# Moving the energy projection into the first stage through DRAM, computing the mean by TensorE, and reordering one VectorE step of the attention loop, in an eight-core attention and feed-forward kernel

## The chip, the cores and the metric

The kernel runs on all 8 cores of one Trainium2 chip. Each core takes one half (2048 tokens, "own") of one of four sequences and recomputes what it needs of the other half, so the cores exchange nothing. The metric is the device time in microseconds of the slowest core; lower is better.

## The reference

With 4 sequences of 4096 tokens and width 1024, and a hidden width of 3072:

```python
def attn(x, W_spin, b_spin, W_global, W_J, beta):
    s = einsum('bni,oi->bno', x, W_spin) + b_spin
    mean_field = mean(s, axis=1, keepdims=True)
    global_influence = einsum('bmd,od->bmo', mean_field, W_global)
    energy_fields = einsum('bnd,od->bno', s, W_J)
    scores = einsum('bnd,bmd->bnm', energy_fields, s) / sqrt(1024)
    local_field = einsum('bnm,bmd->bnd', softmax(scores), s)
    return tanh(beta * (s + global_influence + local_field))

def ffn(x, w_gate, w_up, w_down):        # int weights / 127
    return (silu(x @ wg.T) * (x @ wu.T)) @ wd.T

x = x + layernorm(attn(layernorm(x)))
x = x + layernorm(ffn(layernorm(x)))
```

## The kernel before

Semaphores are set by hand, and each engine executes its instructions in the order in which the Python code emits them. A `block.tensor`, `block.vector`, `block.gpsimd` or `block.sync` call appends to one engine's list at once; what goes to ScalarE is collected by `s_add` and appended in the same order. `st`, `sv` and `ss` count finished work of TensorE, VectorE and ScalarE. A wait holds up everything behind it on its engine.

Stage A (L271 to L290) runs over 32 token tiles of 128 tokens: 16 own ones, then 16 of the other half. For tile k, VectorE takes the LayerNorm statistics (`pa_stats`, L177 to L181), ScalarE the square root (L188), VectorE the reciprocal and the normalised bf16 tile `xn_bf` (`pa_apply`, L201, L206). ScalarE's queue issues a DMA transpose to `xnT_sb` (`pa_xntr`, L223), TensorE multiplies by W_spin (`pa_mm`: 2 bias matmuls of L243 and 16 of L247), ScalarE casts the sum to `s_tok` (`pa_bias`, L258) and issues a second transpose into `s_FM` (`pa_stra`, L268). `s_tok` holds s with tokens on partitions, `s_FM` the same with features on partitions; both stay in SBUF. The loop at iteration k emits stats(k), apply(k-1), xntr(k-1), bias(k-2), stra(k-2), mm(k-1) in this order. The small buffers have two slots each. On ScalarE this makes the repeating order sqrt(k), xntr(k-1), bias(k-2), stra(k-2).

Stage B (L292 to L409) starts when all of stage A is over. GpSimd loads W_J and W_global with a cast to bf16 (L317, L320). 32 groups of 8 matmuls each (L343, `m` over 8 feature blocks, `tb` over 4 blocks of 512 own tokens) make `energyT`, which stays in SBUF; VectorE copies each group out of PSUM (L353, four slots). After every fourth group it also sums a feature block of `s_FM` (L357) for the mean. Then a chain of small steps makes the global term `g_bc`: 16 matmuls (L375), a copy (L385), two broadcasts (L393, L402).

Stage C (L411 to L664) runs over 16 own query tiles `qt`, each with 4 quarters `qi` of 1024 keys. A quarter is 16 matmuls into one of three PSUM slots (`c_scq`, L443), a maximum (L462) and a bias (L466) on VectorE (`c_fvq`), an exponential on ScalarE (L487, `c_fexp`), and a DMA transpose to `PT_sb` (L506, `c_fptr`). After quarter 3 a correction factor `cfac` (L532, L536, L546) rescales the four transposed quarters (L561), and 64 matmuls (L593) multiply them by `s_tok` into `ps_pv2`. Then come `fv4` (L615, L620) and `fv5` (L642 to L647) on VectorE with a tanh (L633) between them on ScalarE, and a DMA of the tile to DRAM (L654). Emission around one query tile is: quarters 2 and 3 of qt, `cfac`, scq(qt+1, 0), rescale, fvq(qt+1, 0), the 64 matmuls, exp and transpose of (qt+1, 0), all of quarter 1 of qt+1, then fv4, tanh, fv5 of qt.

After that come a second LayerNorm (875 to 960 us of the span) and the feed-forward stages; the change adds to them only two waits.

Of the kernel before, what the change touches and what calls it, by code (L numbers as in the profile page):

```python
# [15 lines left out]
P = 128  # L16
# [19 lines left out]
def build_program():  # L36
# [13 lines left out]
    attn_d = nc.dram_tensor("attn_sc", [T, D], BF16, kind="ExternalOutput").ap()  # L50
    x1_d = nc.dram_tensor("x1_sc", [T, D], F32, kind="ExternalOutput").ap()

    ctx = ExitStack()
    with ctx:
# [220 lines left out]
        for k in range(NT_ALL + 2):
            if k < NT_ALL:
                pa_stats(k)
            if 1 <= k < NT_ALL + 1:
                pa_apply(k - 1)
                pa_xntr(k - 1)  # L280
            if 2 <= k:
                pa_bias(k - 2)
                pa_stra(k - 2)
            if 1 <= k < NT_ALL + 1:
                pa_mm(k - 1)
                if (k - 1) % 2 == 1:
# [20 lines left out]
        ps_e = eB(nc.psum_tensor("ps_e", [P, 4, 512], F32))  # L307

        pa_done_st = rec[("mm", NT_ALL - 1)]

        def pb_gp(gp):
            gp.wait_ge(sv.h, sv_pa_done)
# [4 lines left out]
            gp.dma_start(out=wjT_sb[:],  # L317
                         in_=wjT_d.rearrange("(j p) d -> p j d", p=P)
                         ).then_inc(dwB.h, 16)
# [4 lines left out]
        dwB.n += 16  # L324
        dwC.n += 16

        mf_raw = eB(nc.sbuf_tensor("mf_raw", [P, KC], F32))
        for m in range(KC):
            for tb in range(4):
                slot = (m * 4 + tb) % 4  # L330
                prev = rec.get(("e_evac", m * 4 + tb - 4), 0)

                def fte(t, m=m, tb=tb, slot=slot, prev=prev):
                    if m == 0 and tb == 0:
                        t.wait_ge(dwB.h, 16)
                        t.wait_ge(sv.h, max(sv_pa_done, sv_ones))
                        t.wait_ge(ss.h, ss_pa_done)
                        for s_, v_ in pa_tr_done:
                            t.wait_ge(s_.h, v_)
                    if prev:  # L340
                        t.wait_ge(sv.h, prev)
                    for j in range(KC):
                        i = t.matmul(ps_e[:, slot, :],  # L343
                                     wjT_sb[:, j, m * P:(m + 1) * P],
                                     s_FM[:, j, tb * 512:(tb + 1) * 512],
                                     start=(j == 0), stop=(j == KC - 1))
                    vinc(st, i)
                block.tensor(fte)
                rec[("e_mm", m * 4 + tb)] = st.n

                def fve(v, m=m, tb=tb, slot=slot):
                    v.wait_ge(st.h, rec[("e_mm", m * 4 + tb)])
                    i = v.tensor_copy(out=energyT[:, m, tb * 512:(tb + 1) * 512],  # L353
                                      in_=ps_e[:, slot, :])
                    vinc(sv, i)
                    if tb == 3:
                        i = v.reduce_sum(out=mf_raw[:, m:m + 1],  # L357
                                         in_=s_FM[:, m, :], axis=AX.X)
                        vinc(sv, i)
                block.vector(fve)  # L360
                rec[("e_evac", m * 4 + tb)] = sv.n

        def pb_v1(v):
            v.wait_ge(sv.h, rec[("e_evac", KC * 4 - 1)])
            i = v.tensor_scalar_mul(out=mfT_bf[:], in0=mf_raw[:], scalar1=1.0 / N)
            vinc(sv, i)
        block.vector(pb_v1)
        sv_mfT = sv.n

        def pb_t3(t):  # L370
            t.wait_ge(sv.h, sv_mfT)
            t.wait_ge(dwC.h, 16)
            for nb in range(2):
# [33 lines left out]
        sv_gbc = rec[("gbe", 1)]  # L407
        sv_energy = sv_gbc
        ctxB.close()  # L409
# [15 lines left out]
        attn_wb = eC(nc.sbuf_tensor("attn_wb", [P, 2, D], BF16))  # L425
        st6c = eC(nc.sbuf_tensor("st6c", [P, 12], F32))
        ps_q = eC(nc.psum_tensor("ps_q", [P, 3, 1024], F32))
        ps_pv2 = eC(nc.psum_tensor("ps_pv2", [P, 1024], F32))
        ptx = [dtp[0], dtp[1], dts[0], dts[1]]

        def c_scq(qt, qi):
# [4 lines left out]
            def ftsq(t, qt=qt, qi=qi, slot=slot, w_slot=w_slot):  # L436
                if qt == 0 and qi == 0:
                    t.wait_ge(sv.h, sv_energy)
                if w_slot:
                    t.wait_ge(ss.h, w_slot)  # L440
                for half in range(2):
                    for j in range(KC):
                        i = t.matmul(  # L443
                            ps_q[:, slot, half * 512:(half + 1) * 512],
                            energyT[:, j, qt * P:(qt + 1) * P],
                            s_FM[:, j, qi * 1024 + half * 512:
# [217 lines left out]
        ctxC.close()  # L664
        ctxBC.close()
        ctxA.close()
# [36 lines left out]
        def l2_chunk(c):  # L703
# [6 lines left out]
            def f(sync, c=c, sem=sem, w0=w0, w1=w1, w2=w2, first=first):  # L710
                sync.wait_ge(w0[0].h, w0[1])
                sync.wait_ge(w1[0].h, w1[1])
                if first:
                    sync.wait_ge(st.h, pc_done["st"])
                    sync.wait_ge(sv.h, pc_done["sv"])
                    sync.wait_ge(ss.h, pc_done["ss"])
                    for s_, v_ in pc_done["tr"]:
                        sync.wait_ge(s_.h, v_)
# [276 lines left out]
        for t_i in range(NT_OWN):  # L995
# [62 lines left out]
            def fod(sync, t_i=t_i, par=par):  # L1058
# [76 lines left out]
```

## Time and profile before

| | us |
|---|---|
| median of 2 timed runs | 1558.78 |
| the two runs | 1509.42, 1608.14 |
| the profiled execution | 1505.95 |
| its slowest core (core 0), first to last instruction | 1504.4 |
| the other seven cores | 1485.9 to 1501.7 |
| TensorE busy on core 0 | 1191.0 (79%) |
| VectorE / ScalarE / GpSimd busy | 528.3 / 222.5 / 48.8 |

Stages on core 0, cut at the first and the last matmul of each: stage A's matmuls 29 to 217 us, stage B 217 to 316, stage C 316 to 875, second LayerNorm 875 to 960, feed-forward 960 to 1504. Times of the trace are counted from the first instruction of the core. PE is TensorE's matmuls, PEld its weight loads, DVE VectorE, ACT ScalarE, POOL GpSimd, SP SyncE; a name with q (ACTq) is the engine's sequencer issuing a DMA.

### The profile page before, as it was taken

How to read it: one execution, taken by the hardware profiler on the slowest of the kernel's cores; microseconds unless marked ns; L12 is line 12 of the kernel's file. 1: busy time of each engine (PE TensorE's matmuls, PEld its weight loads, DVE VectorE, ACT ScalarE, POOL GpSimd, SP SyncE). 2: the span in 40 equal slices, each digit the busy share in tenths (PEclk: the TensorE clock that was granted, in tenths of full speed). 3: DMA queues.
4: the chain of work that ended last, by engine and by line, in shares of the span. 5: the costliest groups of instructions: out<-in, count | busy, mean ns of one | idle time of the engine just before them, and what ended most of it. 6: DMA issues, size and time to landing. Idle time of an engine off the chain costs nothing.

```text
span 1504.4 us, 14357 instructions; the slowest of 8 cores (1485.9 to 1504.4 us)
## 1 busy us (share of the span) xinstructions
PE 1191.0 (79%) x5202; PEld 511.8 (34%) x5202; DVE 528.3 (35%) x867; ACT 222.5 (15%) x359; POOL 48.8 (3%) x60
## 2 busy tenths in 40 slices
PE   2777866978888888888788720059999999999997
PEld 0222222423333333333333310024444444444443
DVE  2434314933333333333333237712112212223434
ACT  0222210011111111212211110011111111110000
POOL 0000000000000000000000000010111111000000
PEclk9999897989999999999999875579999999999999
DMA  7879746011222211211221157773463646313232
GB/s 154 182 170 208 157 87 105 0 29 36 41 36 36 36 35 36 42 42 35 43 42 36 36 188 239 222 107 34 42 84 31 83 43 81 32 57 103 94 112 84
DMA packets 226421, 122.61 MB, mean 81 GB/s; under 512 B 203824, under 2 KB 203824, under 8 KB 226352
## 3 DMA queue, kind: packets, MB, share of 16 engines
q10 hardware_dynamic: 156672, 50.35, 16.8%
q0 software_dynamic: 56208, 25.17, 13.9%
q1 hardware_dynamic: 13472, 46.17, 9.7%
q8 instruction: 42, 0.69, 0.2%
q14 instruction: 27, 0.22, 0.1%
HBM read 88.12 MB, written 20.97 MB: 73 GB/s over the span
## 4 chain that ended last, share of the span: by engine, by line
PE 65%; DMA 10%; DVE 9%; ACT 7%; ACTq 6%; issue 3%; DVEq 0%; SPq 0%; POOL 0%; POOLq 0%
PE ps_pv L593 17%; PE ps_g L902 11%; PE ps_d L1006 11%; PE ps_u L913 11%; PE ps_s L247 5%; PE ps_q L443 5%; DMA xnT_sb<-xn_bf 4%; ACT P_sb L487 4%; PE ps_e L343 4%; ACTq L506 4%; DVE qm L462 3%; DMA xn2T<-xn_bf 2%; DMA xs<-x 1%; ACTq L268 1%; ACT attn_wb L633 1%
## 5 line engine op out<-in xcount | busy, mean ns | idle before, releaser
L593 PE MATMUL ps_pv<-s_tok,PT_sb 128*128 128x512 bf16 x1024 | 253.0, 413 | 82.8 <-DVE PT_sb L561 82.8
L902 PE MATMUL ps_g<-xn2T,wg_sb 128*128 128x512 bf16 x768 | 172.3, 383 | 119.4 <-DMA wu_sb<-wuT 119.4
L443 PE MATMUL ps_q<-s_FM,energyT 128*128 128x512 bf16 x1024 | 225.9, 382 | 0.9 <-DVE g_bc L402 0.9
L593 PEld LDWEIGHTS ps_pv<-s_tok,PT_sb 128*128 128x128 bf16 x1024 | 105.8, 104 | 229.9 <-issue 129.5
L913 PE MATMUL ps_u<-xn2T,wu_sb 128*128 128x512 bf16 x768 | 169.7, 379 | 0.0
L1006 PE MATMUL ps_d<-wdT_sb,h_act 128*128 128x512 bf16 x768 | 165.9, 379 | 1.0 <-DVE h_act L936 1.0
L462 DVE TENSOR_REDUCE qm<-ps_q 128x1 f32<-128x1024 f32 x64 | 78.0, 1218 | 251.5 <-PE ps_q L443 250.7
L936 DVE SCALAR_TENSOR_TENSOR h_act<-silu_b,ps_u 128x512 bf16<-128x512 f32 x96 | 66.0, 687 | 283.0 <-PE ps_u L913 283.0
L902 PEld LDWEIGHTS ps_g<-xn2T,wg_sb 128*128 128x128 bf16 x768 | 75.7, 99 | 212.2 <-issue 123.4
L443 PEld LDWEIGHTS ps_q<-s_FM,energyT 128*128 128x128 bf16 x1024 | 100.8, 98 | 123.7 <-issue 4.5
L487 ACT ACTIVATE P_sb<-ps_q,biasq,c_inv 128x1024 bf16<-128x1024 f32 x64 | 77.1, 1205 | 383.4 <-DVE biasq L466 357.8
L247 PE MATMUL ps_s<-wspT_sb,xnT_sb 128*128 128x512 bf16 x512 | 129.9, 399 | 0.0
L1006 PEld LDWEIGHTS ps_d<-wdT_sb,h_act 128*128 128x128 bf16 x768 | 75.1, 98 | 91.9 <-issue 1.5
L913 PEld LDWEIGHTS ps_u<-xn2T,wu_sb 128*128 128x128 bf16 x768 | 75.2, 98 | 90.6
L927 ACT ACTIVATE silu_b<-ps_g 128x512 f32<-128x512 f32 x96 | 57.3, 597 | 270.0 <-DVE h_act L936 154.8
L243 PE MATMUL ps_s<-b_row,ones_row 1*128 1x512 bf16 x64 | 25.8, 404 | 67.7 <-DMA xnT_sb<-xn_bf 60.5
L343 PE MATMUL ps_e<-s_FM,wjT_sb 128*128 128x512 bf16 x256 | 59.1, 391 | 24.6 <-DMA wjT_sb<-wjT 24.0
L247 PEld LDWEIGHTS ps_s<-wspT_sb,xnT_sb 128*128 128x128 bf16 x512 | 46.4, 101 | 66.2 <-issue 24.5
L863 POOL DMA_DIRECT2D wg_sb<-wgT x24 | 21.1, 878 | 1035.3 <-DMA xn2T<-xn_bf 763.6
L561 DVE TENSOR_SCALAR PT_sb<-PT_sb,cfac 128x1024 bf16<-128x1024 bf16 x64 | 28.2, 483 | 68.1 <-ACT cfac L546 64.9
L258 ACT CAST s_tok<-ps_s 128x1024 bf16<-128x1024 f32 x32 | 32.4, 1012 | 116.2 <-PE ps_s L247 116.2
L343 PEld LDWEIGHTS ps_e<-s_FM,wjT_sb 128*128 128x128 bf16 x256 | 25.0, 100 | 58.7 <-issue 31.7
(69 smaller groups left out, 478.1 us busy)
## 6 DMA issues: line engine op xcount, KB each, us to landing
xs<-x SPq DMA_DIRECT2D x16, 1024.0 KB, 6.0
xs<-x SPq DMA_DIRECT2D x4, 2048.0 KB, 13.3
x_sc<-x_buf ACTq DMA_DIRECT2D x16, 512.0 KB, 3.7
xs<-x_sc SPq DMA_DIRECT2D x16, 512.0 KB, 4.9
out<-out_b SPq DMA_DIRECT2D x16, 512.0 KB, 5.7
wg_sb<-wgT POOLq DMA_DIRECT2D x24, 256.0 KB, 4.3
wu_sb<-wuT POOLq DMA_DIRECT2D x24, 256.0 KB, 5.3
wdT_sb<-wdT POOLq DMA_DIRECT2D x4, 1536.0 KB, 13.3
```

The lines of the kernel that those rows point to most:

```text
L247: i = t.matmul(ps_s[:, par, nb * 512:(nb + 1) * 512], xnT_sb[:, par, j * P:(j + 1) * P], wspT_sb[:, j, nb * 512:(nb + 1) * 512], start=Fal ...
L343: i = t.matmul(ps_e[:, slot, :], wjT_sb[:, j, m * P:(m + 1) * P], s_FM[:, j, tb * 512:(tb + 1) * 512], start=(j == 0), stop=(j == KC - 1))
L443: i = t.matmul(ps_q[:, slot, half * 512:(half + 1) * 512], energyT[:, j, qt * P:(qt + 1) * P], s_FM[:, j, qi * 1024 + half * 512: qi * 102 ...
L462: i = v.reduce_max(out=qm4[:, cp, qi:qi + 1], in_=ps_q[:, slot, :], axis=AX.X)
L487: s.activation(out=P_sb[:, qi * 1024:(qi + 1) * 1024], in_=ps_q[:, slot, :], func=AF.Exp, bias=biasq[:, cp, qi:qi + 1], scale=c_inv32[:], ...
L506: s.dma_start_transpose(out=PT_sb[:, par, qi * 1024:(qi + 1) * 1024] .rearrange("p (j q) -> p j q", j=8), in_=P_sb[:, qi * 1024:(qi + 1) * ...
L593: i = t.matmul(ps_pv2[:, nb * 512:(nb + 1) * 512], PT_sb[:, par, cb * P:(cb + 1) * P], s_tok[:, cb, nb * 512:(nb + 1) * 512], start=(cb == ...
L902: i = t.matmul(ps_g[:, tb, :], wg_sb[:, par, j, :], xn2T[:, j, tb * 512:(tb + 1) * 512], start=(j == 0), stop=(j == KC - 1))
L913: i = t.matmul(ps_u[:, tb, :], wu_sb[:, par, j, :], xn2T[:, j, tb * 512:(tb + 1) * 512], start=(j == 0), stop=(j == KC - 1))
L927: s.activation(out=silu_b[:, tb % 2, :], in_=ps_g[:, tb, :], func=AF.Silu).then_inc(ss.h, 1)
L936: i = v.scalar_tensor_tensor(out=h_act[:, hb, tb * 512:(tb + 1) * 512], in0=silu_b[:, tb % 2, :], scalar=INV127, in1=ps_u[:, tb, :], op0=A ...
L1006: i = t.matmul(ps_d[:, par, nb * 512:(nb + 1) * 512], h_act[:, cb, t_i * P:(t_i + 1) * P], wdT_sb[:, cb, nb * 512:(nb + 1) * 512], start=( ...
```

## The change

Four things are done together.

- `energyT` is gone from SBUF. The 32 energy groups are emitted inside stage A's loop, at the end of iteration k, as soon as the four tiles of a token block have been transposed and while fewer than 2(k-3) groups have been emitted. By that rule iterations 5, 9, 13 and 17 emit four groups each and iterations 6, 7, 10, 11, 14, 15, 18 and 19 two each. PSUM has two slots for them. VectorE copies a group to one of two halves of `e_stage`, and GpSimd's queue writes that to DRAM (`e_sc`) in rows of 256 bytes. W_J is loaded at the start, behind W_spin on the same queue.
- Stage B keeps only the load of W_global and the global term. The mean is no longer a VectorE sum over `s_FM` but 64 matmuls of a column of ones with `s_tok`, a scaling, 8 matmuls of one column that turn the row into a column, and a copy.
- Stage C reads its energy tile from `ebuf`, two slots of 256 KB, loaded by SyncE: tiles 0 and 1 after the global term, tile qt+2 after quarter 3 of tile qt.
- In stage C quarter 1 of qt+1 is emitted in the next turn of the loop, which puts it behind fv4, tanh and fv5 of qt. The order of TensorE's list stays as it was; on VectorE and ScalarE quarter 1 changes places with fv4, tanh and fv5.

```diff
+            gp.dma_start(out=wjT_sb[:],
+                         in_=wjT_d.rearrange("(j p) d -> p j d", p=P)
+                         ).then_inc(dwB.h, 16)
...
+        eq_groups = [(m, tb) for tb in range(4) for m in range(KC)]
...
+            def fte(t, m=m, tb=tb, slot=slot, gi=gi):
+                if gi == 0:
+                    t.wait_ge(dwB.h, 16)
+                w4 = rec[("stra4", tb)]
+                t.wait_ge(dts[0].h, w4[0])
+                t.wait_ge(dts[1].h, w4[1])
+                if gi >= 2:
+                    t.wait_ge(sv.h, rec[("e_evac", gi - 2)])
+                for j in range(KC):
+                    i = t.matmul(ps_e[:, slot, :],
+                                 wjT_sb[:, j, m * P:(m + 1) * P],
+                                 s_FM[:, j, tb * 512:(tb + 1) * 512],
+                                 start=(j == 0), stop=(j == KC - 1))
...
+            def fve(v, m=m, tb=tb, slot=slot, gi=gi, w_wr=w_wr):
+                v.wait_ge(st.h, rec[("e_mm", gi)])
+                if w_wr:
+                    v.wait_ge(w_wr[0].h, w_wr[1])
+                i = v.tensor_copy(out=e_stage[:, slot, :], in_=ps_e[:, slot, :])
...
+            def fgw(gp, m=m, tb=tb, slot=slot, gi=gi, sem=sem):
+                gp.wait_ge(sv.h, rec[("e_evac", gi)])
+                gp.dma_start(
+                    out=e_sc_w[:, 4 * tb:4 * tb + 4, m, :],
+                    in_=e_stage[:, slot, :].rearrange("p (a t) -> p a t", a=4)
+                    ).then_inc(sem.h, 16)
...
+            while (eg_state["i"] < len(eq_groups)
+                   and ("stra", 4 * eq_groups[eg_state["i"]][1] + 3) in rec
+                   and eg_state["i"] < max(0, (k - 3)) * 2):
+                emit_energy_group()
...
-                        i = v.reduce_sum(out=mf_raw[:, m:m + 1],
-                                         in_=s_FM[:, m, :], axis=AX.X)
...
+        def pb_t1(t):
+            t.wait_ge(ss.h, ss_pa_done)
+            t.wait_ge(sv.h, max(sv_pa_done, sv_e_done, sv_ones))
+            for nb in range(2):
+                for k in range(NT_ALL):
+                    i = t.matmul(ps_m[0:1, nb * 512:(nb + 1) * 512],
+                                 ones_col[:], s_tok[:, k, nb * 512:(nb + 1) * 512],
...
         c_quarter(0, 0)
-        c_quarter(0, 1)
         for qt in range(NT_OWN):
...
-            for qi in (2, 3):
+            for qi in (1, 2, 3):
                 c_quarter(qt, qi)
+
+            if qt + 2 < NT_OWN:
+                e_load(qt + 2)
...
                 c_fexp(qt + 1, 0)
                 c_fptr(qt + 1, 0)
-                c_scq(qt + 1, 1)
-                c_fvq(qt + 1, 1)
-                c_fexp(qt + 1, 1)
-                c_fptr(qt + 1, 1)
```

## Rows read from the trace of the kernel before

**Rows 1.** Stages of core 0: length, busy time per engine, granted TensorE clock, DMA share, GB/s

```profile
29.00:217.00 188.00, 148.38 (x576) 52.20 (x575) 68.72 (x143) 40.63 (x61) 0.00 (x0) 0.95 0.74 158
217.00:316.00 99.00, 66.19 (x275) 27.08 (x276) 57.52 (x44) 0.29 (x1) 1.79 (x2) 0.83 0.30 46
316.00:875.00 559.00, 476.16 (x2048) 206.49 (x2046) 186.61 (x347) 104.71 (x160) 0.00 (x0) 0.93 0.19 38
```

**Rows 2.** The page's costliest groups: busy us, mean ns, idle before and its releaser

```profile
L593 PE MATMUL ps_pv<-s_tok,PT_sb 128*128 128x512 bf16 x1024 | 253.0, 413 | 82.8 <-DVE PT_sb L561 82.8
...
L443 PE MATMUL ps_q<-s_FM,energyT 128*128 128x512 bf16 x1024 | 225.9, 382 | 0.9 <-DVE g_bc L402 0.9
...
L243 PE MATMUL ps_s<-b_row,ones_row 1*128 1x512 bf16 x64 | 25.8, 404 | 67.7 <-DMA xnT_sb<-xn_bf 60.5
L343 PE MATMUL ps_e<-s_FM,wjT_sb 128*128 128x512 bf16 x256 | 59.1, 391 | 24.6 <-DMA wjT_sb<-wjT 24.0
```

**Rows 3.** Timeline (start us, us, instruction) of stage A's ScalarE-to-TensorE loop

```profile
134.63 1.01 ACT L258 CAST s_tok<-ps_s 128x1024 bf16<-128x1024 f32 x1 [3.65 <-PE ps_s L247]
...
137.19 1.25 ACTq L223 DMA_TRANSPOSE xnT_sb<-xn_bf  x1
...
140.61 0.37 PE L243 MATMUL ps_s<-b_row,ones_row 1*128 1x512 bf16 x1 [1.77 <-DMA xnT_sb<-xn_bf]
```

**Rows 4.** The same timeline, VectorE's statistics and normalisation

```profile
138.53 0.69 DVE L177 BATCH_NORM_STATS2 st<-xs 128x6 f32<-128x512 f32 x1
...
139.92 0.21 DVE L181 BATCH_NORM_AGGREGATE mvb<-st 128x2 f32<-128x12 f32 x1
...
141.76 0.17 DVE L201 RECIPROCAL rsig<-sqv 128x1 f32<-128x1 f32 x1 [1.64 <-ACT sqv L188]
...
142.11 0.81 DVE L206 TENSOR_SCALAR xn_bf<-xs,mvb,rsig 128x1024 bf16<-128x1024 f32 x1 [0.18 <-DVE rsig L201]
```

**Rows 5.** Timeline, TensorE: first bias matmul of tile 4, then tile 31

```profile
54.56 0.37 PE L243 MATMUL ps_s<-b_row,ones_row 1*128 1x512 bf16 x1 [1.75 <-DMA xnT_sb<-xn_bf]
...
211.83 0.37 PE L243 MATMUL ps_s<-b_row,ones_row 1*128 1x512 bf16 x1 [1.67 <-DMA xnT_sb<-xn_bf]
...
214.28 1.90 PE L247 MATMUL ps_s<-wspT_sb,xnT_sb 128*128 128x512 bf16 x8
```

**Rows 6.** Timeline of stage B: its load, and the starts of its parts

```profile
220.95 0.91 POOL L317 DMA_DIRECT2D wjT_sb<-wjT  x1 [217.86 <-DMA s_FM<-s_tok]
...
240.19 21.93 PE L343 MATMUL ps_e<-s_FM,wjT_sb 128*128 128x512 bf16 x88 [24.01 <-DMA wjT_sb<-wjT]
...
305.52 5.91 PE L375 MATMUL ps_m<-wglT_sb,mfT_bf 128*1 128x512 bf16 x16 [5.65 <-DVE mfT_bf L365]
...
315.73 19.73 PE L443 MATMUL ps_q<-s_FM,energyT 128*128 128x512 bf16 x80 [0.94 <-DVE g_bc L402]
```

**Rows 7.** DMA issues: size, then us from issue to landing

```profile
wjT_sb<-wjT POOLq DMA_DIRECT2D x1, 2048.0 KB, 18.5
...
wg_sb<-wgT POOLq DMA_DIRECT2D x24, 256.0 KB, 4.3
```

**Rows 8.** Timeline of stage C, one turn between two query tiles

```profile
526.64 13.98 PE L443 MATMUL ps_q<-s_FM,energyT 128*128 128x512 bf16 x64
530.36 1.23 DVE L462 TENSOR_REDUCE qm<-ps_q 128x1 f32<-128x1024 f32 x1 [15.83 <-PE ps_q L443]
...
531.87 1.28 DVE L615 SCALAR_TENSOR_TENSOR tmp<-ps_pv,rinv,g_bc 128x1024 f32<-128x1024 f32 x1
...
537.59 1.20 DVE L462 TENSOR_REDUCE qm<-ps_q 128x1 f32<-128x1024 f32 x1
...
539.20 1.21 ACT L487 ACTIVATE P_sb<-ps_q,biasq,c_inv 128x1024 bf16<-128x1024 f32 x1 [3.23 <-DVE biasq L466]
...
542.03 1.20 ACT L487 ACTIVATE P_sb<-ps_q,biasq,c_inv 128x1024 bf16<-128x1024 f32 x1 [1.53 <-issue]
...
545.75 15.63 PE L593 MATMUL ps_pv<-s_tok,PT_sb 128*128 128x512 bf16 x64 [5.13 <-DVE PT_sb L561]
```

More of the change, by code:

```diff
@@ L273, in pa_stra, with emit_energy_group @@
             rec[("stra", k)] = (sem, sem.n)
+            if k % 4 == 3:
+                rec[("stra4", k // 4)] = (dts[0].n, dts[1].n)
+        e_sc_w = e_d.rearrange("n p j t -> p n j t")
+        eq_groups = [(m, tb) for tb in range(4) for m in range(KC)]
+        eg_state = {"i": 0}
+        def emit_energy_group():
+            gi = eg_state["i"]
+            m, tb = eq_groups[gi]
+            eg_state["i"] = gi + 1
+            slot = gi % 2
+            w_wr = rec.get(("e_wr", gi - 2), 0)
+            def fte(t, m=m, tb=tb, slot=slot, gi=gi):
[11 more added lines that the diff above has]
+                                 start=(j == 0), stop=(j == KC - 1))
+                vinc(st, i)
+            block.tensor(fte)
+            rec[("e_mm", gi)] = st.n
+            def fve(v, m=m, tb=tb, slot=slot, gi=gi, w_wr=w_wr):
[3 more added lines that the diff above has]
+                i = v.tensor_copy(out=e_stage[:, slot, :], in_=ps_e[:, slot, :])
+                vinc(sv, i)
+            block.vector(fve)
+            rec[("e_evac", gi)] = sv.n
+            sem = deG[gi % 2]
+            def fgw(gp, m=m, tb=tb, slot=slot, gi=gi, sem=sem):
[4 more added lines that the diff above has]
+                    ).then_inc(sem.h, 16)
+            block.gpsimd(fgw)
+            sem.n += 16
+            rec[("e_wr", gi)] = (sem, sem.n)
+            if (m, tb) == (KC - 1, tb):
+                rec[("e_tb", tb)] = (deG[0].n, deG[1].n)
         for k in range(NT_ALL + 2):
@@ L289, in build_program @@
                         emit_xchunk(c2)
+            while (eg_state["i"] < len(eq_groups)
+                   and ("stra", 4 * eq_groups[eg_state["i"]][1] + 3) in rec
+                   and eg_state["i"] < max(0, (k - 3)) * 2):
+                emit_energy_group()
+        while eg_state["i"] < len(eq_groups):
+            emit_energy_group()
         s_flush()
@@ L323, in build_program @@
         block.gpsimd(pb_gp)
-        dwB.n += 16
         dwC.n += 16
[L327 to L356, printed above, removed]
-                        i = v.reduce_sum(out=mf_raw[:, m:m + 1],
-                                         in_=s_FM[:, m, :], axis=AX.X)
-                        vinc(sv, i)
-                block.vector(fve)
-                rec[("e_evac", m * 4 + tb)] = sv.n
@@ new lines, in pb_t1 @@
+        def pb_t1(t):
[5 more added lines that the diff above has]
+                                 ones_col[:], s_tok[:, k, nb * 512:(nb + 1) * 512],
+                                 start=(k == 0), stop=(k == NT_ALL - 1))
+            vinc(st, i)
+        block.tensor(pb_t1)
+        st_mf = st.n
@@ L363, in pb_v1, with pb_t2 @@
         def pb_v1(v):
-            v.wait_ge(sv.h, rec[("e_evac", KC * 4 - 1)])
-            i = v.tensor_scalar_mul(out=mfT_bf[:], in0=mf_raw[:], scalar1=1.0 / N)
+            v.wait_ge(st.h, st_mf)
+            i = v.tensor_scalar_mul(out=mf_bf[:], in0=ps_m[0:1, :],
+                                    scalar1=1.0 / N)
             vinc(sv, i)
         block.vector(pb_v1)
+        sv_mf = sv.n
+        def pb_t2(t):
+            t.wait_ge(sv.h, sv_mf)
+            for j in range(KC):
+                i = t.matmul(ps_m2[:, j:j + 1], mf_bf[0:1, j * P:(j + 1) * P],
+                             ones_col[0:1, 0:1], start=True, stop=True)
+            vinc(st, i)
@@ L368, in build_program, with pb_v2 @@
+        block.tensor(pb_t2)
+        st_mfT = st.n
+        def pb_v2(v):
+            v.wait_ge(st.h, st_mfT)
+            i = v.tensor_copy(out=mfT_bf[:], in_=ps_m2[:, 0:KC])
+            vinc(sv, i)
+        block.vector(pb_v2)
         sv_mfT = sv.n
@@ L371, in pb_t3 @@
             t.wait_ge(sv.h, sv_mfT)
-            t.wait_ge(dwC.h, 16)
+            t.wait_ge(dwC.h, dwC.n)
             for nb in range(2):
@@ L426, in build_program @@
         st6c = eC(nc.sbuf_tensor("st6c", [P, 12], F32))
+        ebuf = eC(nc.sbuf_tensor("ebuf", [P, 2, KC, P], BF16))
         ps_q = eC(nc.psum_tensor("ps_q", [P, 3, 1024], F32))
@@ L429, in build_program, with e_load, f @@
         ptx = [dtp[0], dtp[1], dts[0], dts[1]]
+        def e_load(qt):
+            sem = deL[qt % 2]
+            tbw = rec[("e_tb", qt // 4)]
+            w_sc = rec.get(("scq", qt - 2, 3), 0)
+            def f(sync, qt=qt, sem=sem, tbw=tbw, w_sc=w_sc):
+                sync.wait_ge(deG[0].h, tbw[0])
+                sync.wait_ge(deG[1].h, tbw[1])
+                if qt <= 1:
+                    sync.wait_ge(sv.h, sv_gbc)
+                    sync.wait_ge(ss.h, ss_pa_done)
+                    sync.wait_ge(st.h, rec[("gb", 1)])
+                    for s_, v_ in pa_tr_done:
+                        sync.wait_ge(s_.h, v_)
+                    sync.wait_ge(deG[0].h, deG[0].n)
+                    sync.wait_ge(deG[1].h, deG[1].n)
+                if w_sc:
+                    sync.wait_ge(st.h, w_sc)
+                sync.dma_start(out=ebuf[:, qt % 2], in_=e_d[qt]
+                               ).then_inc(sem.h, 16)
+            block.sync(f)
+            sem.n += 16
+            rec[("e_ld", qt)] = (sem, sem.n)
+        e_load(0)
+        e_load(1)
         def c_scq(qt, qi):
@@ L436, in ftsq @@
             def ftsq(t, qt=qt, qi=qi, slot=slot, w_slot=w_slot):
-                if qt == 0 and qi == 0:
-                    t.wait_ge(sv.h, sv_energy)
+                if qi == 0:
+                    w = rec[("e_ld", qt)]
+                    t.wait_ge(w[0].h, w[1])
+                    if qt == 0:
+                        t.wait_ge(sv.h, sv_gbc)
                 if w_slot:
@@ L444, in ftsq @@
                             ps_q[:, slot, half * 512:(half + 1) * 512],
-                            energyT[:, j, qt * P:(qt + 1) * P],
+                            ebuf[:, qt % 2, j, :],
                             s_FM[:, j, qi * 1024 + half * 512:
```

32 lines of the change are left out of this document (17 added, 15 removed).

## The prediction

> **What bounds the kernel now.** I read the stage windows first. TensorE is busy 148.4 of 188 us in stage A, 66.2 of 99 in stage B and 476.2 of 559 in stage C [rows 1], so it sets the time everywhere, but with gaps, and each stage has a gap of its own. The page's costliest groups name them [rows 2]: 82.8 us before the probability-times-value matmuls, waiting for the rescale on VectorE; 67.7 us before stage A's bias matmuls, 60.5 of them on the transposed tile `xnT_sb`; 24.0 us before the energy matmuls, for the load of W_J.
>
> The timeline then shows what closes stage A's loop. ScalarE casts a tile (134.63), issues two transposes, the second of which is the next `xnT_sb` (137.19), and TensorE can go on at 140.61, 3.42 us after that issue [rows 3]. VectorE isn't in this loop: it normalises a tile while TensorE works on an earlier one. From tile 4 (54.56) to tile 31 (211.83) there are 27 tiles in 157.3 us, 5.82 each, while a tile's own matmuls take 216.18 - 211.83 = 4.35 [rows 5]. So 1.47 us per tile is gap and slow clock.
>
> **Stage A after.** Three edits meet here. The 32 energy groups cost TensorE what they did: 59.1 us before, with a slow start of some 2 us in it [rows 2], hence 57.1, or 1.78 a group.
>
> The important part is where the copies out of PSUM stand. VectorE's list becomes stats(k), apply(k-1), copies of iteration k, stats(k+1), apply(k). The last copy waits for the last energy group, which on TensorE stands behind mm(k-1). Queued behind the copy are stats(k+1) and apply(k); for apply(k) waits the transpose of tile k, and for that mm(k), TensorE's next work. So after each iteration with groups TensorE stands still for a whole round trip:
>
> - matmul end to VectorE start 0.23 (526.64 + 13.98/4 = 530.13 against 530.36 [rows 8]);
> - the copy, 0.69 by the nearest row, the statistics of 512 columns;
> - statistics and aggregation 139.92 + 0.21 - 138.53 = 1.60;
> - reciprocal to start of the normalisation 0.35, normalisation 0.81 [rows 4], 0.1 to the issue;
> - transpose until the matmul starts 3.42 [rows 3].
>
> That is 7.2 us. The square roots that it needs are ready, for sqrt(k) was queued an iteration earlier. The emission rule puts groups into 12 iterations, so 12 x 7.2 = 86.4 us. Iterations 8, 12 and 16 have no groups, and VectorE runs ahead in them.
>
> Each such gap also costs clock. In stage C a gap of about 5 us precedes the 64 matmuls of a query tile, and these average 413 ns against 382 of the scores, which follow without a gap [rows 2]: 31 ns x 64 = 2.0 us lost per gap at the lower level (1.2 GHz instead of 2.4). 12 x 2.0 = 24.0. Bounds: 0 if the clock stays up, and at most all of it down.
>
> Where an iteration emits four groups, the copy of the fourth also waits until the write of the second has landed. That copy ends 0.92 after its group, the write lands 0.1 + 4.3 later, by the nearest GpSimd DMA, 256 KB [rows 7]; without the wait the fourth copy would start 2 x 1.78 + 0.23 = 3.8 after the same point. 5.3 - 3.8 = 1.5, four times: 6. The lower bound is 0; at twice the landing time it would be (9.6 - 3.8) x 4 = 23. The traces have no DMA write of 256-byte rows. The Trainium skill has figures for it in "DMA: Bandwidth & Descriptors": "Anatomy of one DMA" gives some 2.0 us plus bytes/436e3, an estimate of 2.3 us for these 128 KB, by which the term of 6 would be 0; "Specifications" says that pieces under 512 bytes are read, modified and written, which speaks against this layout. No row here shows either.
>
> W_J's 2 MB (bf16) now arrive in the first microseconds, beside W_spin and the first x tiles, where DMA is what the first matmul waits for. The load took 18.5 us when issued with W_global's [rows 7]. Between 0 and 18.5 I take half, 9, since the first transpose shares the engines and needn't wait for the whole.
>
> The 16 tiles in question no longer pay their old 1.47: -23.6. Stage A together: 86.4 + 57.1 + 24.0 + 6 + 9 - 23.6 = +158.9 us.
>
> **Stage B after.** Before, 315.73 - 216.18 = 99.6 us pass from the last matmul of stage A to the first score [rows 5, 6]. Now the load of W_global is alone, issued at the same point: 220.95 - 216.18 = 4.8 us after the end, and by W_J's row usable 240.19 - 220.95 = 19.2 us later, so at 24.0. Beside it runs the mean: cast of the last tile 1.0, 64 matmuls at 13.98/64 = 0.218 us, that is 14.0, a scaling of 1024 columns 1.2 (as the maximum over as many), then 8 tiny matmuls and a copy, some 2. That is about 19, and is hidden under the load; if the load came in no time it would be what counts, 5 us earlier. The rest of the chain is unchanged, 315.73 - 305.52 = 10.2 [rows 6]. New and exposed is the first load of `ebuf`, 256 KB, issued only after the global term: 4.3 by the row of that size plus 0.1 [rows 7]. 24.0 + 10.2 + 4.4 = 38.6, so -61.0. The 8 sums over `s_FM` on VectorE vanish with the energy groups.
>
> **Stage C after.** Count from the end P of the value matmuls (526.64 here) [rows 8]. Before, VectorE takes quarter 1's maximum at P+3.7, when its scores are done, then fv4 from 531.87, waits for tanh, does fv5 and reaches quarter 2's maximum at 537.59, though its scores were done at P+7.0. Its exponential starts at 539.20, P+12.6, and the next value matmuls at 545.75, P+19.1, 6.55 after it. After the change fv4 starts at P+0.2 and lasts with tanh and fv5 537.59 - 531.87 = 5.7. Quarter 1's maximum starts at P+5.9, its exponential 539.20 - 537.59 = 1.6 later, at P+7.55. Exponentials follow each other at 542.03 - 539.20 = 2.83, so quarter 2's is at P+10.4. Quarter 3's then is at P+13.2; its maximum, with scores done at P+10.5, is ready by P+12.3. Value matmuls: 10.4 + 6.55 = P+16.9. TensorE's own work of 13.98 still lies under that. Gain 19.1 - 16.9 = 2.2 us, on 15 turns: -32.7. The loads of the later `ebuf` tiles are issued nearly a whole turn (34 us) before they are needed, against 4.3 to land; without this cover each would cost its 4.3.
>
> **Sum.** 158.9 - 61.0 - 32.7 = +65.2 us against the profiled execution's 1505.95: **1571 us**, 4.3% slower. The 1558.78 shown is the median of 1509.42 and 1608.14, of which the profile matches the lower; I compare with that level.
>
> **The rivals.**
>
> *The gaps swallow the groups (faster).* Stage A has 188 - 148.4 = 39.6 us without matmuls. If VectorE's queued copies didn't delay the next tile, the 12 round trips with their clock, 110.4 us, and the write waits, 6, fall away: 65.2 - 116.4 = -51, 1455 us. It decides where a round trip with its clock falls from 9.2 to under 9.2 - 65.2/12 = 3.8 us. Against it: the transpose alone is 3.42 and can't be issued before the copy. Chance 0.06.
>
> *Half a round trip.* If part of the 7.2 is hidden (stats finished early), say 3.6 a time, 43 us fewer: 1528. Chance 0.08.
>
> *Stage C gains nothing*, because another chain (transposes, ScalarE's issues) holds the value matmuls at P+19: 1571 + 33 = 1604. Chance 0.1. Its mirror: the shorter gap of 2.9 us keeps the clock up, 15 x 2.0 = 30 more: 1541. Chance 0.14.
>
> *The clock stays low through the 16 tiles.* The work of four tiles and eight groups is 4 x 4.35 + 8 x 1.78 = 31.6 us at full clock, so 126.6 for the four blocks; doubling it instead of losing 24 adds 102.6: 1674. For it speaks that TensorE would work only about half the time. Against it: the value matmuls recover after their gap. Chance 0.07.
>
> *Writes of 256-byte rows take twice as long*, the rule named above: 23 instead of 6: 1588. And if the transposes, which share the DMA engines with these writes, took half as long again (5.1 for 3.42), 12 times: +20, 1591. Chance 0.15 together.
>
> **How the numbers follow.** The forecast itself has 0.4. From 1530 (mirror case, start-up at 0, some stall hidden) to 1630 (transposes later, stage C without gain, start-up at 18.5) about 8 in 10. A measurement of this kernel can tell some 2% from no change, so 1476 to 1536 counts as the same. Slower: the forecast and all rivals above 1536, 0.83. Same: half a round trip and a part of the mirror, 0.11. Faster: 0.06.
>
> **What would show it.** In the changed profile: gaps of about 7 us before bias matmuls of tiles 5, 6, 7, 9, 10, 11 and so on, put down to the transpose, with stats and normalisation right behind a copy; tile 31 ending near 375 us; first score some 39 us later; idle before the value matmuls about 2.9 us a turn instead of 5.1. Wrong would be: no gap behind the copies, a lower clock in the whole of stage A, or the wait before the value matmuls unchanged.

## The result, and the profile after

| | before | after |
|---|---|---|
| median, us | 1509.98 (10 runs) | 1569.86 (11 runs) |
| ratio, 95% interval | | 1.0421 (1.0395 to 1.0447) |
| profiled execution, span of the slowest core | 1504.4 | 1568.4 |

The change makes the kernel 4.2% slower; 4.3% was forecast. Some executions of either kernel are slower for reasons of their own, with a lower clock on four or more of the cores; they are in the medians, and the ratio leaves them out. The total hides two misses of opposite sign. The next table has the stages of the profiled executions, each the mean over the 8 cores: first matmul; stage A up to the end of tile 31's matmuls; stage B up to the first score; stage C up to the last value matmul; the second LayerNorm; the feed-forward part, from its first to its last matmul. On core 0 of the kernel before, that first matmul stands at 994 us of the span and not at the 960 given above as the cut. The lower rows are the kernels of the experiments.

| kernel | first matmul | A | B | C | LN2 | feed-forward | median of runs |
|---|---|---|---|---|---|---|---|
| before | 30.5 | 184.6 | 96.1 | 557.0 | 117.9 | 500.5 | 1510 |
| after | 36.6 | 357.2 | 32.9 | 502.8 | 119.5 | 500.4 | 1569.9 |
| c_only | 30.5 | 184.5 | 97.4 | 500.5 | 120.2 | 500.3 | 1450.8 |
| c_back | 36.8 | 354.6 | 34.5 | 557.4 | 122.1 | 500.3 | 1622.4 |
| xs_wait | 33.2 | 333.8 | 32.9 | 503.3 | 118.6 | 500.2 | 1544.2 |
| defer1 | 36.9 | 237.3 | 33.2 | 502.8 | 117.7 | 500.7 | 1454.3 |
| gap_c1 | 29.9 | 187.9 | 96.3 | 540.0 | 116.7 | 500.4 | 1496.4 |
| gap_c2 | 29.4 | 187.1 | 97.5 | 552.6 | 119.1 | 500.2 | 1504.1 |
| late_wj | 29.8 | 373.4 | 32.9 | 503.2 | 119.7 | 500.5 | 1579.4 |
| spread | 30.2 | 220.1 | 34.6 | 502.4 | 119.4 | 500.4 | 1430.1 |
| spread_early | 36.4 | 203.3 | 35.1 | 502.5 | 121.2 | 500.5 | 1420.1 |
| spread_xs | 33.2 | 212.2 | 34.9 | 502.3 | 120.2 | 500.2 | 1423.5 |

Start and stage A together rise by 6.1 + 172.6 = 178.7 us (158.9 forecast), stage B falls by 63.2 (61.0), stage C by 54.2 (32.7).

The page's costliest groups of the changed kernel (busy us, mean ns, idle before and its releaser) are to be read against [rows 2]:

```profile
L678 PE MATMUL ps_pv<-s_tok,PT_sb 128*128 128x512 bf16 x1024 | 235.0, 392 | 49.1 <-DVE PT_sb L646 49.1
...
L252 PE MATMUL ps_s<-b_row,ones_row 1*128 1x512 bf16 x64 | 29.0, 453 | 170.0 <-DMA xnT_sb<-xn_bf 168.6
...
L256 PE MATMUL ps_s<-wspT_sb,xnT_sb 128*128 128x512 bf16 x512 | 147.3, 440 | 0.0
...
L306 PE MATMUL ps_e<-s_FM,wjT_sb 128*128 128x512 bf16 x256 | 57.2, 379 | 0.6 <-DMA s_FM<-s_tok 0.6
```

The wait for the transposed tile has grown from 60.5 to 168.6 us (both hold the wait for the very first matmul, 28.9 and 37.6 us), the wait for the rescale has shrunk from 82.8 to 49.1, and the energy matmuls cost TensorE what they did (57.2 for 59.1). The energy groups themselves wait for next to nothing. What they do to their neighbours is the matter.

One gap of stage A in the timeline of the changed kernel (start us, us, instruction, idle before it), from the last group of an iteration to the next tile:

```profile
94.64 1.67 PE L306 MATMUL ps_e<-s_FM,wjT_sb 128*128 128x512 bf16 x7
...
96.49 0.69 DVE L318 CAST e_stage<-ps_e 128x512 bf16<-128x512 f32 x1 [1.04 <-PE ps_e L306]
97.10 0.68 DVE L186 BATCH_NORM_STATS2 st<-xs 128x6 f32<-128x512 f32 x1
...
98.92 0.81 DVE L215 TENSOR_SCALAR xn_bf<-xs,mvb,rsig 128x1024 bf16<-128x1024 f32 x1 [0.18 <-DVE rsig L210]
...
99.86 1.23 ACTq L232 DMA_TRANSPOSE xnT_sb<-xn_bf  x1
...
103.21 0.58 PE L252 MATMUL ps_s<-b_row,ones_row 1*128 1x512 bf16 x1 [6.89 <-DMA xnT_sb<-xn_bf]
```

This is the forecast chain step by step: matmuls end at 96.3, copy, statistics, normalisation, transpose, and TensorE starts again 6.9 us after it stopped. But the next such gap is longer:

```profile
115.52 0.81 DVE L215 TENSOR_SCALAR xn_bf<-xs,mvb,rsig 128x1024 bf16<-128x1024 f32 x1 [0.18 <-DVE rsig L210]
...
116.41 29.58 SPq L168 DMA_DIRECT2D xs<-x  x2
116.47 1.23 ACTq L232 DMA_TRANSPOSE xnT_sb<-xn_bf  x1
...
124.32 0.58 PE L252 MATMUL ps_s<-b_row,ones_row 1*128 1x512 bf16 x1 [11.40 <-DMA xnT_sb<-xn_bf]
```

Two things were released by one normalisation: the transpose, and SyncE's load of the next x chunk (1 MB) into the buffer that it had read. The row merges two such loads; the first is issued at 116.41, the transpose at 116.47, and the matmul starts 7.85 us after the transpose's issue instead of 3.35. The 12 gaps of this core, the slowest (core 3), are 11.92, 6.89, 11.40, 11.40, 6.85, 10.75, 10.78, 7.03, 10.56, 10.79, 7.01 and 10.84 us: four of 6.95 on the mean and eight of 11.06, together 116.2.

One turn of stage C after the change, against [rows 8]:

```profile
637.34 13.97 PE L678 MATMUL ps_pv<-s_tok,PT_sb 128*128 128x512 bf16 x64 [2.84 <-DVE PT_sb L646]
...
651.14 13.98 PE L526 MATMUL ps_q<-s_FM,ebuf 128*128 128x512 bf16 x64
651.48 1.28 DVE L696 SCALAR_TENSOR_TENSOR tmp<-ps_pv,rinv,g_bc 128x1024 f32<-128x1024 f32 x1 [10.68 <-PE ps_pv L678]
...
657.01 1.20 DVE L545 TENSOR_REDUCE qm<-ps_q 128x1 f32<-128x1024 f32 x1
...
661.43 1.20 ACT L570 ACTIVATE P_sb<-ps_q,biasq,c_inv 128x1024 bf16<-128x1024 f32 x1 [1.52 <-issue]
...
667.95 13.97 PE L678 MATMUL ps_pv<-s_tok,PT_sb 128*128 128x512 bf16 x64 [2.83 <-DVE PT_sb L646]
```

From P = 651.14, quarter 1's maximum stands at P+5.9, quarter 2's exponential at P+10.3, the value matmuls at P+16.8: within 0.1 us of the forecast. What wasn't in the forecast's sum is the length of the value matmuls: 64 of them take 13.97 us now, 15.63 in [rows 8]. They start at the full 2.4 GHz after a gap of 2.84 us, where they started at 1.2 GHz after 5.13. Not every turn gained this. On this core ten of the 16 turns take 13.97 us; the first, the last and four between them, two of these after gaps of 2.83 and 2.85 us, still take 15.4 to 16.7. The mean is 392 ns here and 384 on core 0, where 14 turns take 13.97, against 413.

### The profile page after: what moved, and what is told of

It reads as the page before. It is cut to its first block, busy times and chain, and to the rows that moved or that the text cites. A ratio compares the mean times of both kernels' runs of the same rounds, so it can differ in the third digit from the quotient of the medians.

```text
span 1568.4 us, 14760 instructions; the slowest of 8 cores (1549.0 to 1568.4 us)
## 1 busy us (share of the span) xinstructions
PE 1204.3 (77%) x5274; PEld 516.8 (33%) x5274; DVE 494.8 (32%) x860; ACT 222.5 (14%) x359; POOL 72.9 (5%) x92
## 4 chain that ended last, share of the span: by engine, by line
PE 60%; DMA 13%; DVE 11%; ACT 6%; ACTq 5%; issue 4%; DVEq 0%; SPq 0%; POOL 0%; POOLq 0%
PE ps_pv L678 15%; PE ps_g L984 11%; PE ps_d L1088 11%; PE ps_u L995 11%; PE ps_s L256 7%; DMA xnT_sb<-xn_bf 7%; ACT P_sb L570 4%; ACTq L589 4%; PE ps_e L306 3%; DMA xn2T<-xn_bf 2%; PE ps_s L252 1%; DVE tmp L696 1%; DMA xs<-x 1%; DVE tmp L701 1%; DVE qm L545 1%
## 5 line engine op out<-in xcount | busy, mean ns | idle before, releaser
L678 PE MATMUL ps_pv<-s_tok,PT_sb 128*128 128x512 bf16 x1024 | 235.0, 392 | 49.1 <-DVE PT_sb L646 49.1
L526 PE MATMUL ps_q<-s_FM,ebuf 128*128 128x512 bf16 x1024 | 226.0, 382 | 4.1 <-DMA ebuf<-e_sc 4.1
L678 PEld LDWEIGHTS ps_pv<-s_tok,PT_sb 128*128 128x128 bf16 x1024 | 101.6, 100 | 182.5 <-issue 71.8
L252 PE MATMUL ps_s<-b_row,ones_row 1*128 1x512 bf16 x64 | 29.0, 453 | 170.0 <-DMA xnT_sb<-xn_bf 168.6
L256 PE MATMUL ps_s<-wspT_sb,xnT_sb 128*128 128x512 bf16 x512 | 147.3, 440 | 0.0
L526 PEld LDWEIGHTS ps_q<-s_FM,ebuf 128*128 128x128 bf16 x1024 | 100.8, 98 | 126.7 <-issue 7.5
L318 DVE CAST e_stage<-ps_e 128x512 bf16<-128x512 f32 x32 | 22.1, 692 | 203.7 <-PE ps_e L306 194.2
L696 DVE SCALAR_TENSOR_TENSOR tmp<-ps_pv,rinv,g_bc 128x1024 f32<-128x1024 f32 x16 | 20.5, 1284 | 184.1 <-PE ps_pv L678 184.1
L256 PEld LDWEIGHTS ps_s<-wspT_sb,xnT_sb 128*128 128x128 bf16 x512 | 50.3, 109 | 79.9 <-issue 46.3
L252 PEld LDWEIGHTS ps_s<-b_row,ones_row 1*128 1x128 bf16 x64 | 6.0, 94 | 202.6 <-issue 202.6
L306 PE MATMUL ps_e<-s_FM,wjT_sb 128*128 128x512 bf16 x256 | 57.2, 379 | 0.6 <-DMA s_FM<-s_tok 0.6
```

Of the source, the lines that this page charges most:

```text
L256: i = t.matmul(ps_s[:, par, nb * 512:(nb + 1) * 512], xnT_sb[:, par, j * P:(j + 1) * P], wspT_sb[:, j, nb * 512:(nb + 1) * 512], start=Fal ...
L306: i = t.matmul(ps_e[:, slot, :], wjT_sb[:, j, m * P:(m + 1) * P], s_FM[:, j, tb * 512:(tb + 1) * 512], start=(j == 0), stop=(j == KC - 1))
L526: i = t.matmul(ps_q[:, slot, half * 512:(half + 1) * 512], ebuf[:, qt % 2, j, :], s_FM[:, j, qi * 1024 + half * 512: qi * 1024 + (half + 1 ...
L678: i = t.matmul(ps_pv2[:, nb * 512:(nb + 1) * 512], PT_sb[:, par, cb * P:(cb + 1) * P], s_tok[:, cb, nb * 512:(nb + 1) * 512], start=(cb == ...
```

## The experiments

The theory after reading the two traces: (1) stage A's loss comes from where the energy copies stand in VectorE's list, and the part above the forecast from x loads that collide with the transposes; (2) stage C's gain comes from its new order alone, part of it through the clock. Ten kernels were run; all ratios below are to the runs of the kernel before on the same chip.

**c_only: stage C's new order alone**

```diff
         c_quarter(0, 0)
-        c_quarter(0, 1)
...
-            for qi in (2, 3):
+            for qi in (1, 2, 3):
...
-                c_scq(qt + 1, 1)
-                c_fvq(qt + 1, 1)
-                c_fexp(qt + 1, 1)
-                c_fptr(qt + 1, 1)
```

> The kernel before with stage C's new order alone: quarter 1 of qt+1 stands behind fv4, tanh and fv5 of qt; stages A and B as before. Theory: the reordering alone makes stage C's gain, 54 us on the mean of the cores (558.9 to 500.4 on core 0), partly from the shorter gap (5.1 to 2.8 us) and partly because TensorE then keeps its clock: about 1456 us. Rival 1: the gain comes from reading the energy tile from the small double buffer instead of energyT, or from the changed stage before it; then the reordering alone gives under half of it, 1480 or more. Rival 2: only the gap counts, 2.2 us a turn, 33 us: 1477, with the value matmuls still at a mean of 413 ns.

Measured 1450.8 us, ratio 0.9622 (0.9603 to 0.9641). Stage C takes 500.5 us on the mean instead of 557.0. The row of the value matmuls (core 3):

```profile
L592 PE MATMUL ps_pv<-s_tok,PT_sb 128*128 128x512 bf16 x1024 | 228.0, 384 | 48.9 <-DVE PT_sb L560 48.9
```

So the reordering alone makes the whole gain. On this core idle time falls by 33 us (82.1 before), as reckoned, and the mean by 27 ns (411 before); rival 2 (1477, mean unchanged) is out.

**c_back: the changed kernel with stage C's old order.** The same edit the other way round, on the changed kernel.

> The changed kernel with stage C's order of before put back; the energy groups in stage A, the mean by TensorE and the double-buffered energy tile stay. Theory: parts add, so this is the changed kernel plus some 54 us: 1624 us, idle before the value matmuls back at 82 us and their mean at 410 ns or so. Rival: if the order and the rest interact (stage C's loads, different clock), the difference to the changed kernel is under 30 us, below 1600.

Measured 1622.4 us, 1.0752 (1.0727 to 1.0777); stage C 557.4, and the row on core 3 is back as it was:

```profile
L679 PE MATMUL ps_pv<-s_tok,PT_sb 128*128 128x512 bf16 x1024 | 250.5, 410 | 82.3 <-DVE PT_sb L647 82.3
```

The parts add: the rest of the change costs 112 us, the order gives back 53 to 59. The rival falls.

**xs_wait: x loads kept off the transposes**

```diff
             w_ss = rec.get(("apply", 2 * c - 3), 0)
+            w_xt = rec.get(("xntr", 2 * c - 3), 0)
...
                     sync.wait_ge(sv.h, w_ss)
+                if w_xt:
+                    sync.wait_ge(w_xt[0].h, w_xt[1])
```

> The changed kernel with one wait more on SyncE: the load of an x chunk (1 MB) also waits until the transpose of the tile that freed its buffer has landed. Theory: in the changed kernel the normalisation of an odd tile releases that tile's transpose and the x load in the same moment; the transpose then takes 4.2 us longer in 8 of the 12 gaps (10.6 to 11.9 us against 6.9). With the wait all 12 gaps are near 7 us and the time falls by 20 to 35 us, to about 1540. Rival: the long gaps come from the writes of energy rows, or from the second transpose of the loop; then they stay at 11 and the time moves by less than 6 us, or rises because x arrives later.

Measured 1544.2 us, 1.0237 (1.0213 to 1.0260): 25.6 us faster than the changed kernel by an added wait. The first two gaps of its stage A (core 7), the first of which was of the long kind:

```profile
80.07 0.58 PE L255 MATMUL ps_s<-b_row,ones_row 1*128 1x512 bf16 x1 [7.37 <-DMA xnT_sb<-xn_bf]
97.04 0.58 PE L255 MATMUL ps_s<-b_row,ones_row 1*128 1x512 bf16 x1 [7.00 <-DMA xnT_sb<-xn_bf]
```

All 12 lie between 6.85 and 7.37 and sum to 84.6 us, 31.6 less than without the wait. Stage A gains 23.4 of these: x comes later now, and some tiles without groups wait more (one 3.47 us). The first matmul also comes 3.4 us earlier (33.2 for 36.6), most likely because the third x load, issued at 39.7 us and not at 20.4, no longer runs beside the first transposes; no run shows that alone. The collision is shown; energy writes and the second transpose, which were left as they are, don't make the long gaps.

**defer1: the copies behind the next tile's statistics and normalisation**

```diff
             if 1 <= k < NT_ALL + 1:
                 pa_apply(k - 1)
+                flush_copies(k - 1)
...
-        ps_e = e1(nc.psum_tensor("ps_e", [P, 2, 512], F32))
+        ps_e = e1(nc.psum_tensor("ps_e", [P, 4, 512], F32))
```

`flush_copies(k - 1)` emits the copies and writes of iteration k-1's groups; `e_stage` and the write semaphores have four slots as well.

> The changed kernel with VectorE's copies of an iteration's energy groups placed behind the statistics and normalisation of the next iteration, and four slots instead of two in PSUM, in e_stage and in the semaphores of the writes. Same matmuls, same copies, same DMAs. Theory: the place of the copies in VectorE's list makes the gaps of 7 to 11 us; out of that place the round trip runs beside mm and the groups, and stage A loses most of the 116 us of gaps and the 24 us of clock: between 1430 and 1490 us. Rival: stage A is limited by DMA (transposes, x, energy writes share the engines); then the gaps shift to other waits and the time stays above 1530.

Measured 1454.3 us, 0.9639 (0.9591 to 0.9686): 115.6 us faster than the changed kernel with the same matmuls, copies and bytes. Its timeline behind four energy groups:

```profile
105.98 7.07 PE L313 MATMUL ps_e<-s_FM,wjT_sb 128*128 128x512 bf16 x32 [0.36 <-DMA s_FM<-s_tok]
...
112.98 0.38 PE L252 MATMUL ps_s<-b_row,ones_row 1*128 1x512 bf16 x1
113.23 0.69 DVE L327 CAST e_stage<-ps_e 128x512 bf16<-128x512 f32 x1 [1.03 <-PE ps_e L313]
```

Tile 9's first matmul starts as the last group ends, while VectorE copies. With xs_wait that settles (1). The place of the copies and the number of slots were changed together: with two slots a third group would wait on TensorE for the first copy, which now stands further back. But defer1 is not told apart from c_only (1450.8), which leaves the energy groups where they were. Stage A is 52.7 us longer than before for 57 us of groups, the start 6.4, and stage B gives 62.9. So the groups still fill almost none of the 40 us in which stage A has no matmuls: where two or four stand in one iteration they lengthen it by their full time, and the 16 iterations without any keep their gaps.

**gap_c1 and gap_c2: the gap in stage C made longer again.** c_only with n = 1 or 2 copies on ScalarE that nothing reads:

```diff
                 s.wait_ge(sv.h, wv)
+                for z in range(n):
+                    s.copy(out=dly[:, z, :], in_=s_tok[:, 0, :])
                 s.activation(out=cfac[:, cp, :], in_=dcol[:, cp, :],
                              func=AF.Exp).then_inc(ss.h, 1)
```

> The kernel before with stage C's new order alone (1450.8 us) and one copy of 1024 columns on ScalarE, which nothing reads, ahead of each correction factor. Theory: the gap before the value matmuls grows by the length of the copy, some 1.0 us, from 2.8 to 3.8; if the clock hangs on the length of the gap, some of the 16 turns lose it again: 16 us from the gap and up to 10 from the clock, 1467 to 1477. Rival: the clock doesn't depend on the gap; 1467 and a mean of the value matmuls unchanged.

> The same with two such copies: gap about 4.8 us, nearly that of the kernel before (5.1). Theory: the clock is lost as it was before, the value matmuls' mean goes back to 405 ns or more, and the time is 32 us (gaps) and some 20 us (clock) above 1450.8, about 1500. Rival: the reordering itself keeps the clock, so only the gaps come back: 1483, mean near that of the order without copies.

Measured 1496.4 (0.9917, 0.9886 to 0.9947) and 1504.1 us (0.9965, 0.9946 to 0.9985). The rows of core 0, gap_c1 and then gap_c2:

```profile
L595 PE MATMUL ps_pv<-s_tok,PT_sb 128*128 128x512 bf16 x1024 | 253.6, 414 | 65.0 <-DVE PT_sb L563 65.0
```

```profile
L595 PE MATMUL ps_pv<-s_tok,PT_sb 128*128 128x512 bf16 x1024 | 249.3, 409 | 80.2 <-DVE PT_sb L563 80.2
```

With one copy the idle time grows by some 16 us, but stage C by 540.0 - 500.5 = 39.5: 24 us are clock. With two, 31 are idle time and 52.1 - 31 = 21 clock. Compared with c_only, the kernel before has 33 and 56.5 - 33 = 23.5. So the reordering doesn't keep the clock, the short gap does, and the loss is whole already at 3.8 us. I had expected a half-way state at 3.8 (1467 to 1477); that was wrong. Single turns of gap_c1 differ. On core 0 three of the 16 kept the full clock, and others took up to 16.9 us. One turn stays at full clock after a gap of 3.82 us, the next, after 3.85, falls to the lower level with its third matmul (granted clock 0.89 over the turn, against 1.00):

```profile
587.07 13.97 PE L595 MATMUL ps_pv<-s_tok,PT_sb 128*128 128x512 bf16 x64 [3.82 <-DVE PT_sb L563]
...
618.71 15.66 PE L595 MATMUL ps_pv<-s_tok,PT_sb 128*128 128x512 bf16 x64 [3.85 <-DVE PT_sb L563]
```

**late_wj: W_J loaded after tile 0**

```diff
+                if k == 1:
+                    def late_wj(gp, w=rec[("mm", 0)]):
+                        gp.wait_ge(st.h, w)
+                        gp.dma_start(out=wjT_sb[:],
+                                     in_=wjT_d.rearrange("(j p) d -> p j d",
+                                                         p=P)
+                                     ).then_inc(dwB.h, 16)
+                    block.gpsimd(late_wj)
```

> The changed kernel with W_J's load issued only when the matmuls of tile 0 are done, not at the start. Theory: the first matmul goes back from 36.6 us (mean of the cores) to 30.5 us, and the whole by some 6 us, to 1564, since nothing needs W_J before tile 4. Rival: the load then collides with transposes and x loads of tiles 1 to 4 and the time is the same or longer, 1570 or more.

Measured 1579.4 us, 1.0470 (1.0433 to 1.0507): 9.5 slower than the changed kernel. The rival holds. The first matmul is 6.8 us earlier, but the transpose of tile 2, the third tile (not tile 1, as the text for spread_early below has it), now runs beside the 2 MB, which are issued 2.1 us ahead of it, and beside an x load issued 1.5 us behind it (core 2):

```profile
60.73 0.58 PE L249 MATMUL ps_s<-b_row,ones_row 1*128 1x512 bf16 x1 [19.29 <-DMA xnT_sb<-xn_bf]
```

**spread: one group in nearly each iteration.** defer1 with the copies two iterations late and W_J loaded after tile 0, and

```diff
-                   and eg_state["i"] < max(0, (k - 3)) * 2):
+                   and eg_state["i"] < max(0, k - 4) * 8 // 7):
```

> The copies deferred as before in this study, but by two iterations, the 32 energy groups spread over iterations 5 to 33, about one in each, and W_J loaded after tile 0. Theory: stage A before had 40 us without matmuls, 1.5 us a tile, since its loop through ScalarE is longer than a tile's matmuls; with one group of 1.78 us in each iteration TensorE has 6.1 us of work against a loop of 5.8, so the groups fill these gaps. Stage A then takes some 205 to 215 us instead of 237, the total 1415 to 1435: faster than the new order of stage C alone (1450.8). Rival: the DMA waits of stage A grow with the work beside them and stage A stays at 235: 1450.

Measured 1430.1 us, 0.9489 (0.9451 to 0.9527), with stage A at 220.1: better than c_only by 21 us, as the theory has it, though stage A is above the 205 to 215 named. The long wait at tile 2 seen in late_wj stands in it too, with 16.3 to 19.6 us on the eight cores; with W_J's load at the start (next) it is gone and stage A is 16.8 us shorter.

**spread_early and spread_xs: the same with W_J's load at the start, and with the wait of xs_wait as well**

> The spread kernel (1430.1 us) with W_J's load back at the start, behind W_spin. Loading it after tile 0 cost the changed kernel 9.5 us, since tile 1's transpose then shares the DMA engines with it (a gap of 19 us at tile 1); at the start it delays the first matmul by 6 us instead. Theory: the same holds here, 1430 - 10 = 1420. Rival: in this kernel it is hidden either way, 1430.

> The same, and each x load waits for the landing of the transpose that was released with it. Theory: the collision lengthens transposes that are now mostly hidden behind the energy groups, so little is left to gain, 0 to 5 us (1415 to 1420). Rival: transposes stretched by x loads still set stage A's pace, and it gains 10 us or more.

spread_early: 1420.1 us, 0.9398 (0.9361 to 0.9434), as expected, and the fastest kernel of the study. Stage A takes 203.3 us, 18.7 more than before for the 57 us of energy groups, and of these the gaps paid 38. TensorE's waits for the transposed tile in it are, on core 2 (total us, times, longest; the longest is that for the first matmul, so 9.3 us are left for the other six):

```profile
PE ps_s L252 <- DMA xnT_sb<-xn_bf: 46.5, 7, 37.2
```

spread_xs: 1423.5 us, 0.9423 (0.9389 to 0.9458), not told apart from spread_early. The wait that gave 25.6 us where transposes were exposed gives nothing where they are hidden: in the profiled executions the first matmul comes 3.2 us earlier and stage A takes 8.9 us longer.

## Why the prediction was right, point by point

*The round trip in stage A* was right in place, cause and size: 12 gaps, in the tiles named, each starting with a copy and ending with a transpose; 6.95 us where nothing collides, 7.2 forecast. Deferring the copies removed it.

*Its last term was mis-sized.* "Transpose until the matmul starts 3.42" came from an undisturbed row. Eight of the twelve gaps hold a transpose that an x load slows by 4.1 us: 33 us more than summed. Against these 33 stand 3 of the shorter round trip (12 times 0.25), 6 of the write wait, 3 of the clock and 3 of the start, all measured below the forecast; with the other tiles' gaps, of which somewhat less vanished than the 23.6 reckoned, this makes the 19.8 us by which start and stage A together exceed the forecast. The prediction asked only whether the energy writes would slow transposes (a rival at +20 us), and not what else the same normalisation releases. The answer could have been read before: `emit_xchunk` waits for `apply`, and the chain of waits of the kernel before has, at such a place,

```profile
113.39 5.87 DMA xnT_sb<-xn_bf
```

where the x load of that place was issued 2.4 us ahead of it, against 3.10 to 3.43 for eight others in the chain. Two more of its transposes beside an x load took 5.04 (at 66.96) and 6.41 (at 171.27). In that kernel it was mostly hidden behind another tile's matmuls; once the trip was exposed, each collision counted in full.

*Clock in stage A*: 24.0 forecast. The 576 matmuls of L252 and L256 take 176.3 us in place of 155.7, 20.6 more; the granted clock falls to 0.82 in this stage from 0.95 [rows 1]. (The 155.7 are core 0's and the 176.3 core 3's, each the slowest of its profile.) The rival of a clock that stays low throughout is out.

*The write wait* was forecast at 6 and was nearly nothing. The writes landed in 2.4 us, not the 4.3 of the nearest row:

```profile
e_sc<-e_stage POOLq DMA_DIRECT2D x32, 128.0 KB, 2.4
```

In the four blocks of four groups the fourth copy starts 0.41 to 0.45 us after its group ends, where copies without such a wait start after 0.17. Here the Trainium skill ("DMA: Bandwidth & Descriptors", "Anatomy of one DMA") had the better figure: by its formula the estimate was 2.3 us. What the skill states in "Specifications" of the same page, that pieces under 512 bytes are read, modified and written, cost nothing that shows here; the rival built on it was wrong.

*The start*: 9 forecast between 0 and 18.5, 6.1 measured.

*Stage B*: -61.0 forecast, -63.2 measured. The load of W_global landed in 16.6 us instead of the 18.5 taken from W_J's row and stayed what the global term waits for (4.46 us, with the mean long done), and the first `ebuf` tiles landed in 2.9 instead of 4.3.

*Stage C*: the new chain was right to 0.1 us a turn, idle time 33 us less as forecast. The step that failed is the clock: the prediction charged a gap in stage A with 2.0 us of slow clock, but left the same charge on the shortened gap of stage C and put its removal among the rivals ("the shorter gap keeps the clock up", 0.14). It was this that happened, with 21 us, where up to 30 were named.

So the two misses, +19.8 in stage A with the start and -21.5 in stage C, cancel. The total of 1571 against 1569.9 is closer than the terms deserve; either miss alone would have given some 1550 or 1590, both inside the range.

## What to carry to other kernels

Work that fills an idle engine also queues its helpers (here the copies out of PSUM) on other engines; look for what stands behind them in those lists, and put the copy after whatever the filled engine needs next. Give each gap only as much as it holds: the same 32 groups cost stage A and the start 178.7 us in blocks with the copies in the wrong place, 59 in blocks with the copies deferred, and 25 spread one by one. When a hidden transfer comes into the open, list everything that its own releaser releases too; a wait that looks like a loss can keep it alone on the DMA engines.

## What the runs showed of the hardware that was not expected

- How a gap is paid for twice: with gaps of 2.84 us the value matmuls of most turns ran at 2.4 GHz throughout (mean 384 to 393 ns over the cores and kernels), with 3.8 and more many of a turn's first ones ran at 1.2 GHz (mean 406 to 419). Lengthening the gap by 1.0 us cost 2.5 us a turn (39.5 over 16). The length of the gap alone doesn't decide: 3.82 and 3.85 us went different ways in neighbouring turns. In stage A of the kernel before (core 0) the two tiles after a gap of 3.02 us (at 147.98) kept a granted clock of 1.00, while those after one of 1.73 us (at 158.37) had 0.84 on the mean.
- A DMA transpose of 256 KB on ScalarE's queue lets the matmul start 3.4 us after its issue when alone, about 7.8 with a 1 MB load issued on SyncE's queue in the same moment. In late_wj, with the 2 MB load on GpSimd's queue and an x load beside it, the matmul started 20.9 us after the transpose's issue, and issuing it held ScalarE's queue for 16.4 us, against 1.25 when alone:

```profile
39.79 16.38 ACTq L229 DMA_TRANSPOSE xnT_sb<-xn_bf  x1
```

- Writes of 256-byte rows to DRAM, 128 KB each, landed in 2.4 us.
